# Feed-forward of a transformer block: the row index is computed before the gate product, and GpSimd's stores lose their waits

**Trace summary.** The page is one execution under the profiler, slowest core; times in us unless marked ns, Lnnn a source line. Parts: engine busy times, 40 slices in busy tenths (PEclk is TensorE's granted clock), DMA queues, the critical chain, the costliest instruction groups (busy, mean ns, idle before and its releaser), DMA issues.

```text
span 793.6 us, 33993 instructions
## 1 busy us (share of the span) xinstructions
PE 716.1 (90%) x10144; PEld 615.7 (78%) x10144; DVE 602.5 (76%) x2346; ACT 529.5 (67%) x1444; POOL 377.9 (48%) x681
## 2 busy tenths in 40 slices
PE   4987899999999999999999999999989279999993
PEld 1476788888888888888888888888877179999993
DVE  6756578787888888878787878787876648888883
ACT  2365577777777777777777777777765157777771
POOL 2123245444544444445444544454443417777785
PEclk9999899999999999999999999999999679999997
DMA  2146533433343334333333343333431345455440
GB/s 71 40 127 178 149 95 103 104 93 90 101 105 95 90 104 104 93 90 104 103 94 90 104 102 94 90 97 105 98 82 52 113 122 150 135 147 134 133 139 13
DMA packets 118838, 81.99 MB, mean 103 GB/s; under 512 B 15887, under 2 KB 113441, under 8 KB 118800
## 3 DMA queue, kind: packets, MB, share of 16 engines
q1 hardware_dynamic: 111840, 63.20, 32.2%
q0 software_dynamic: 6528, 17.72, 6.1%
q10 hardware_dynamic: 432, 0.61, 0.2%
HBM read 49.87 MB, written 32.15 MB: 103 GB/s over the span
## 4 chain that ended last, share of the span: by engine, by line
PE 58%; DMA 22%; SPq 7%; issue 6%; DVE 3%; ACT 2%; POOL 1%; ACTq 0%; POOLq 0%; DVEq 0%
DMA stack<-parts_dram 20%; PE o_ps L1003 9%; PE ring L1125 8%; PE ring L986 5%; PE f_ps L1080 4%; PE o_ps L1135 4%; SPq L330 4%; PE f_ps L943 4%; PE f_ps L1135 4%; PE m_ps L1073 4%; PE ring L978 3%; PE ring L1106 3%; PE o_ps L996 3%; PE m_ps L943 2%; SPq L266 2%
## 5 line engine op out<-in xcount | busy, mean ns | idle before, releaser
L646 DVE TENSOR_TENSOR scoresT<-ring,causal 128x512 f32<-128x512 f32 x256 | 170.5, 688 | 15.7 <-PE ring L978 8.7
L978 PE MATMUL ring<-qfT,kfT 64*128 64x128 f32 x2048 | 150.0, 286 | 0.2 <-ACT kfT L514 0.2
L978 PEld LDWEIGHTS ring<-qfT,kfT 64*128 64x128 f32 x2048 | 125.4, 189 | 18.8 <-issue 11.2
L422 POOL TENSOR_TENSOR split_r<-qkT,parts 128x256 f32<-128x256 f32 x64 | 42.8, 669 | 182.4 <-ACT parts L531 182.4
L507 ACT ACTIVATE qfT<-ring 128x512 f32<-128x512 f32 x128 | 76.5, 598 | 71.3 <-PE ring L986 71.3
L986 PE MATMUL ring<-stack,proj_st 96*128 96x128 bf16 x1024 | 81.8, 223 | 26.4 <-DMA stack<-parts_dram 23.6
L1003 PE MATMUL o_ps<-scoresT,vaug 128*32 128x128 f32 x2048 | 97.2, 279 | 0.1
L425 POOL TENSOR_TENSOR parts<-split_r,parts 128x256 bf16<-128x256 f32 x64 | 43.2, 674 | 104.7 <-ACT parts L546 104.1
L986 PEld LDWEIGHTS ring<-stack,proj_st 96*128 96x128 bf16 x1024 | 61.8, 99 | 36.4 <-issue 19.6
L470 POOL DMA_INDIRECT out_x<-spare,res_i x72 | 71.8, 997 | 22.9 <-issue 19.8
L435 POOL DMA_INDIRECT dispatch<-stage,slot_i x64 | 65.1, 1018 | 32.2 <-DVE stats L734 18.3
(11 more groups left out here) (200 smaller groups left out, 1808.3 us busy)
## 6 DMA issues: line engine op xcount, KB each, us to landing
parts_dram<-parts SPq DMA_DIRECT2D x192, 64.0 KB
stack<-parts_dram SPq DMA_DIRECT2D x64, 192.0 KB, 3.0
stack<-parts_dram SPq DMA_DIRECT2D x64, 128.0 KB, 3.1
xt<-dispatch SPq DMA_DIRECT2D x36, 200.0 KB, 2.5
qfT<-dispatch SPq DMA_DIRECT2D x36, 200.0 KB, 2.5
x_in<-in_L_attn_x SPq DMA_DIRECT2D x64, 64.0 KB, 2.5
stack<-parts_dram SPq DMA_DIRECT2D x64, 64.0 KB, 3.2
w_sb<-in_L_ffn_w SPq DMA_DIRECT2D x16, 256.0 KB
```

The costliest lines, as they stand in the source:

```text
L646: v.tensor_tensor(scoresT[:, 4 * k:4 * k + 4, :], ring[:, (base + k) % 4, :].rearrange("p (j t) -> p j t", j=4), causal[:, None, :].to_bro ...
L978: last = mm(ring[:, (base + 2 * G + h) % 4, P * (j % 4):P * (j % 4) + P], kfT[rows, j, :], qfT[u % 2][rows, j, :], start=True, stop=True, ...
```

**Starting point.**

- median of 3 runs: 794.14 us (793.2 to 795.23)
- profiled execution, time: 795.4 us
- profiled execution, span: 793.6 us
- granted TensorE clock, mean: 0.968
- PE, share of the span: 90%
- DVE, share of the span: 76%
- ACT, share of the span: 67%
- POOL, share of the span: 48%
- 660 to 780 us: DVE before y1 (L917), waiting for nothing visible: 7.5 us in 23 waits, longest 0.5
- 660 to 780 us: POOL before the store (L470), waiting for nothing visible: 17.5 us in 57 waits, longest 0.4

**Reference program.**

```python
top_idx = jnp.argmax(gate_logits, axis=-1)
for e in range(NUM_EXPERTS):
    mask = (top_idx == e)[..., None].astype(x.dtype)
    h = jax.nn.relu(jnp.einsum('bsd,df->bsf', x, w1[e]) + b1[e])
    y = jnp.einsum('bsf,fd->bsd', h, w2[e]) + b2[e]
    out = out + mask * y
...
x = x + gb * _L0_ffn_ref(h, ...)
```

**Patch.** VectorE computes `res_i` before `y2` in place of after the last relu part, and both count on the same semaphore (four per tile in place of three); `y2` waits for `res_i`. GpSimd's addition of tile j waits for `y2` of j and for the addition before it; the store of tile j-1, which follows it, has no waits and no semaphore increment of its own. SyncE's load waits for the addition alone.

```diff
@@ SyncE
                     sp.wait_ge(s["res_done"], (i - 1) * FUNROLL + u + 1)
                     settled(sp)
-                    sp.wait_ge(s["res_i_done"], (i - 1) * FUNROLL + u + 1)
-                    settled(sp)
                     load_rows(first_row(i * FUNROLL + u), u)
@@ GpSimd
             def add(j, u, i):
                 wait(pool, stored[u], 16 * i)
-                pool.wait_ge(s["y_steps"], 3 * j + 3)
+                wait(pool, s["res_done"], j)
+                pool.wait_ge(s["y_steps"], 4 * j + 4)
                 g.tensor_tensor(res[u][:, :], y2[:, u % 2, :], xt[u][:, COL_X:COL_X + E], ALU.add).then_inc(s["res_done"], 1)
-            def store(j, u):
-                pool.wait_ge(s["res_done"], j + 1)
-                pool.wait_ge(s["res_i_done"], j + 1)
-                settled(pool)
+            def store(u):
+
                 g.indirect_dma_start(out=out_rows, out_offset=bass.IndirectOffsetOnAxis(ap=res_i[u][:, 0:1], axis=0),
...
-            store(FTILES - 1, FUNROLL - 1)
+            pool.wait_ge(s["res_done"], FTILES)
+            store(FUNROLL - 1)
@@ ScalarE
-                    wait(act, s["y_steps"], 3 * (m - 1) + 1)
+                    wait(act, s["y_steps"], 4 * (m - 1) + 1)
@@ VectorE
                 if exists(1):
                     relu(2)
                 if exists(-1):
-                    dve.wait_ge(s["y_steps"], 3 * j + 1)
+                    wait(dve, stored[slot_], 16 * (gr + (u - 1) // FUNROLL))
+                    v.tensor_scalar(res_i[slot_][:, :], xt[slot_][:, COL_ID:COL_ID + 1], nowhere[:, bass.ds(j, 1)], None,
+                                    ALU.add).then_inc(s["y_steps"], 1)
+                    dve.wait_ge(s["y_steps"], 4 * j + 2)
                     v.tensor_tensor(y2[:, slot_ % 2, :], y1[:, slot_ % 2, :], xt[slot_][:, COL_G:COL_G + E], ALU.mult).then_inc(s["y_steps"], 2)
                 if exists(1):
                     relu(3)
-                if exists(-1):
-                    wait(dve, stored[slot_], 16 * (gr + (u - 1) // FUNROLL))
-                    v.tensor_scalar(res_i[slot_][:, :], xt[slot_][:, COL_ID:COL_ID + 1], nowhere[:, bass.ds(j, 1)], None,
-                                    ALU.add).then_inc(s["res_i_done"], 1)
@@ TensorE
-                    wait(pe, s["y_steps"], 3 * (m - 2) + 1)
+                    wait(pe, s["y_steps"], 4 * (m - 2) + 1)
```

More of the change, by code:

```diff
@@ L190, in adaln_block @@
             *(f"xt{k}" for k in range(FUNROLL)), "w1_set", "w2_set", "xtT_ready", "xtT_done", "hid_ready", "hid_lo_done",
-            "hid_hi_done", "y_ready", "y_steps", "res_done", "res_i_done", *(f"out{k}" for k in range(FUNROLL)))}
+            "hid_hi_done", "y_ready", "y_steps", "res_done", *(f"out{k}" for k in range(FUNROLL)))}
         stacked = [s[f"stack{k}"] for k in range(2)]
@@ L475, in _ @@
                 if u:
-                    store(u - 1, u - 1)
+                    store(u - 1)
             with pool.Fori(1, FTILES // FUNROLL) as i:
@@ L479, in _ @@
                     add(i * FUNROLL + u, u, i)
-                    store(i * FUNROLL + u - 1, (u - 1) % FUNROLL)
-            store(FTILES - 1, FUNROLL - 1)
+                    store((u - 1) % FUNROLL)
+            pool.wait_ge(s["res_done"], FTILES)
+            store(FUNROLL - 1)
             for u in range(FUNROLL):
```

**Forecast.** The prediction took TensorE's matmuls in the feed-forward, one tile about every 1.90 us, as the bound; about -0.4 us at the end and possibly 0.3 us at the last tile, covered by GpSimd's queue, gave 793.8 us, range 792.0 to 798.0.

**Effect.** The kernel needs nearly the same time, 0.39% more.

The change makes the kernel slower by 0.4%: 796.44 us (median of 22 runs, 792.53 to 801.13) against 793.13 us for the kernel before (22 runs), ratio 1.0039 with a 95% interval of 1.0024 to 1.0055. The profiled execution has a span of 794.9 us, against 793.6.

A forecast was written before the change was run, and what follows sets the result against it.

The forecast's parts named there:

- the rival told below: VectorE, feed-forward: 0.33 us idle before bias addition in two of three tiles, 1.97 us per tile, 798.5 us; slower 0.28.
- TensorE sets the pace at 1.90 us per tile: Feed-forward: TensorE busy 40.00 of 40.00 us; time moves only through a new TensorE stall or at the end.
- GpSimd's waits count only at the end: End of kernel: four gaps from addition to store, each shortened by an estimated 0.1 us, give about -0.4 us.
- The index costs VectorE 0.3 us from start to start: VectorE, ahead of the gate product, which waits for the index: some 0.3 us in place of 0.12.
- VectorE's unbroken stretch: VectorE, each feed-forward tile: grows from 1.57 us to about 1.75, still under TensorE's 1.90.
- The slack before TensorE's load: Second hidden-layer part ends 0.3 us later, 722.8 in place of 722.51; TensorE loads at 723.13, so slack remains.

**Why the prediction was wrong.**

The forecast was a change too small to see, 793.8 us; the kernel became 0.4% slower, to which it had given a chance of 0.28. The measured 796.44 us lie inside its range of 792.0 to 798.0 because it reached up towards the rival told below.

The main cause of the slowdown is the place of the row index on VectorE. The gate product waits for an instruction that runs directly in front of it on its own engine. With that order VectorE needs 15.68 us for the eight tiles of a loop where TensorE needs 15.15, and TensorE waits for it; six passes of the loop at 0.53 us each make, as an estimate, 3.2 of the 3.45 us that the feed-forward lost. With the index moved one place further up, so that a relu part covers the wait, and all else as changed, the kernel took 794.32 us (0.9982 of the kernel before, which took 795.13 beside it, interval 0.9958 to 1.0007, where the change had 1.0039) and TensorE its 361 matmuls per 40 us again.

- *TensorE sets the pace at 1.90 us per tile and only a new stall of it can cost time.* Right for the kernel before; the stall came. In the kernel after TensorE stands idle for 0.33 us ahead of a weight load, which by the code needs the relu part that ended at 707.16, 0.24 us before the load; the profile names no releaser.
- *GpSimd's waits count only at the end and give about 0.4 us.* Right that they do not matter in the loop, wrong in the mechanism at the end: the store still starts 0.17 us after the addition. GpSimd's part alone measured 0.9998 (0.9970 to 1.0026), and with its waits put back the changed kernel kept its loss (1.0042). What follows the last matmul did shrink, from 13.10 to 12.75 us, but not by these waits: it took 12.86 us with them put back and 13.14 with GpSimd's part alone. That the size is near the 0.4 us is luck.
- *The index costs VectorE 0.3 us from start to start in place of 0.12.* Right: 0.31 us in the trace.
- *VectorE's unbroken stretch, from bias addition to the end of the w2 copy, grows from 1.57 to 1.75 us, still under 1.90, so VectorE keeps up.* This is the step that failed. It added up the instructions of one tile and put the time that VectorE's queue needs between them, and at the loop's turn, at nothing. In the changed kernel the ordinary tile takes 1.87 to 1.88 us from bias addition to bias addition: 0.77 to the product and 1.10 from there to the next. The copy of w2 also grew, from 0.52 to 0.65 us beside GpSimd's addition, but that does not set the 1.10: where the copy took 0.41 or 0.42 us in the same trace, the tile took 1.88 and 1.87 all the same. And one tile under 1.90 was the wrong bound. Once in eight tiles the loop's turn adds 0.47 us of idle time, so what must fit into TensorE's 15.15 us is the sum of a whole loop; seven tiles at 1.87 to 2.03 us and one at 2.35 give 15.7. With VectorE's loop written out, and the index where the change put it, the kernel took 793.32 us (0.9989, interval 0.9956 to 1.0022).
- *Idle time before the bias addition might come more often; VectorE would then need 1.97 us per tile and the kernel 798.5 us.* The right rival with a wrong trigger. VectorE's mean tile in the loop is 1.96 us (15.68 / 8), but the visible idle time became rarer (8 times, 3.1 us, where it was 23 times, 7.5 us): the longer copy fills the time in which the queue would have stood. The rival charged 63 tiles, where the loop holds 48, and so came out too high.
- *The slack before TensorE's load (0.62 us before) covers 0.3 us.* Right for a single late tile and of no use for the sum: the buffer between two engines takes up a late tile, not a lower rate.

The copy's growth is real but not needed for the loss. When GpSimd's addition was made to wait for the copy, the copy fell to 0.42 us in most tiles, and the kernel still took 799.97 us (1.0064, interval 1.0036 to 1.0091): the next bias addition started no sooner, since VectorE's queue reads the next expert's number there. That the gap is this read was shown by moving the read behind the index: the gap left the copy and came back, longer, before the product (805.87 us, 1.0136 of the kernel before). Why the read costs more there, and which part of a tile's 1.10 us belongs to the read and which to the other work of the queue, stays open.

**What to carry to other kernels.**

An instruction that waits for its own engine's last result costs more than its time: put something independent between the two, and the wait is covered. When an engine is near the pace of the one that sets it, compare the sums over a whole loop, the turn's idle time included, not one tile's unbroken stretch; a shorter instruction buys nothing where the queue sets the tile (1.87 us with a copy of 0.42 as with one of 0.65). And read the count of instructions in a window beside the busy share: TensorE stayed 99% busy while it did 3.6% less.

**What the runs showed of the hardware.**

- VectorE's copy of 128x512 f32 took 0.41 to 0.43 us at its shortest, 0.52 to 0.53 where an addition on GpSimd began 0.21 us before it, and 0.64 to 0.65 where the addition began 0.08 to 0.09 us before it. In the kernel whose addition waits for the copy, it also took 0.51 to 0.68 us with no addition beside it, where a store of GpSimd had started 0.56 to 0.73 us before it; where the store had started 0.18 to 0.54 or 0.89 to 0.95 us before, it took 0.41 or 0.42. Additions that began 0.11 us after a copy took 0.72 us in place of 0.45, and that copy 0.53. The Trainium skill (GPSIMD Engine Reference, Key points) says that GpSimd shares its SBUF interfaces with VectorE and names the kinds of VectorE instructions that contend; the trace agrees that the two slow each other, with these numbers, but no run here shows which kind the copy is.
- A product that waited for the 128x1 index directly in front of it started 0.10 to 0.11 us after the index ended; with a relu part between the two it started 0.08 us before the relu part ended.
- The turn of a loop of eight tiles left 0.45 to 0.55 us of idle time on VectorE in both kernels, put down to nothing (one turn of the changed kernel aside, 0.39 us put down to GpSimd's addition). The Trainium skill (Runtime: NRT & Kernel Launch, Instruction fetch mechanics) says that a taken branch can stall the fetch and that unrolling is preferred for it. The run with the loop written out agrees in its time (0.9989 in place of 1.0039), but gaps of 0.23 to 0.42 us remained at single tiles (the longest before a bias addition at 702.34), so the branch is not the only source.
- Reading a value from SBUF into VectorE's queue is not free: put behind the index, it left 0.15 to 1.07 us of idle time before the product, where 0.10 to 0.11 us stood without it.
